# Edge lists counted on two engines, weights folded earlier, and row statistics taken inside neighbouring passes of a graph and feed-forward network

## The chip, the cores and the metric

The kernel runs on one core of a Trainium2 chip, as one program. Its time is the device time in microseconds of one execution. The core has a tensor engine (TensorE, PE in the profile), a vector engine (VectorE, DVE), a scalar engine (ScalarE, ACT), a general engine (GpSimd, POOL) and a sync engine (SyncE, SP), which here only issues transfers. Each runs its own instructions in order; they wait for one another on semaphores. 16 DMA engines move data between DRAM and the core's memory.

## The reference

A network of four blocks over N = 6250 nodes of 256 numbers and E = 100,000 edges, sorted by their target. Each block is added to its input, and each reads the input normalised by row (`_layernorm`). Cut to what matters:

```python
x = x + _L0_gnn_ref(_layernorm(x), edge_index, W, envW, envb)
x = x + _L0_ffn_ref(_layernorm(x)[None], W_fx, b_fx, W_x, b_x, W_slice, b_slice, ...)[0]
x = x + _L1_gnn_ref(_layernorm(x), edge_index, W, a_src, a_dst)
x = x + _L1_ffn_ref(_layernorm(x)[None], W1, b1, Wg, bg, Wd, bd)[0]

# _L0_gnn: two layers, mixture of 4 linear maps per node
    weights = softmax(z @ envW[l] + envb[l])
    agg = _scatter_mean(z[col], row, N)            # row = src, col = dst
    outputs = einsum('nd,kdo->nko', concatenate([agg, z]), W[l]) + z[:, None, :]
    z = relu(einsum('nk,nko->no', weights, outputs))
# _L0_ffn: attention over 64 slices, 8 heads of 64
    slice_weights = softmax((x_mid @ W_slice + b_slice) / clip(temperature, 0.1, 5.0))
# _L1_gnn: graph attention, 8 heads of 32
    h = einsum('ni,hif->hnf', x, W);  s_src = h . a_src;  s_dst = h . a_dst
    ea = exp(leaky(s_src[src] + s_dst[dst]) - m[dst])
    out = segment_sum(hn[src] * ea / (segment_sum(ea)[dst] + 1e-8))
# _L1_ffn: gate over 8 experts, each node goes to its best one
    H = gelu(xf @ W1 + b1);  probs = softmax(H @ Wg + bg);  assign = argmax(probs)
    out = probs[assign] * (H @ Wd[assign] + bd[assign])
```

## The kernel before

The nodes are 50 tiles of 128 rows (`NT`, the last is short); `X` holds all of them in the core's memory, 128 partitions by 50 by 256 numbers. In the mixture it is also called `Z` and holds the mixture's current values. The program is a row of blocks (`with nc.Block()`, or `run_block`, L855), and each ends in a barrier of all engines. What each block's engines do is written out by hand, engine by engine. The order of an engine's work is the order of the code; a `Chain` makes an instruction wait for the one before it on the same engine where it needs its result, and `wait_from` waits for another engine.

**Load** (`constants`, L218). SyncE loads the two edge arrays as `keys[q]` of 128 partitions by 784 numbers: one transfer of 127 rows, one of the short last row. Behind them on the same queue comes `x`, 6.1 MB in one transfer.

**Edge tables** (`edge_tables`, L263). The edges are sorted by source tile. An edge's tile, its list, is `bucket`. The 784 columns are handled as two parts of 392. VectorE counts for each of 49 lists how many edges each partition has (`count_part`: an equality mask whose sum goes to `count`), TensorE adds the counts over partitions (`totals`, L432), and VectorE ranks every edge in its list: `mask_bucket`, `rank_bucket` (a running sum from the list's start), `take_ranks` (a predicated copy into `pos`). `locate` turns positions into a slot and a chunk. Then in the placing loop (`for j in range(PCOLS)`, 392 columns) VectorE makes a one-hot row of the chunk times the value (`to_chunks`, L169), ScalarE makes eight one-hot columns of the slot at a time (`slots`, L187 and L189), and TensorE multiplies the two into a bank of sums (`place`, L196). A matmul on 4-byte numbers is two passes. Between columns VectorE also measures the rows of `X` for the first norm (`measure_row`, every seventh column), counts the lists of part 1 (every fourth column), and from column 204 on ranks a list of part 1 every three columns (`FIRST_RANK`, `RANK_EVERY`). Behind the loop it counts the 50 lists by target (`count_dst`), locates part 1, takes the borders of the targets, and unpacks part 0. ScalarE normalises `X` in place behind its last one-hot columns (L428), and SyncE stores the normalised rows in two halves for the gather.

**Mixtures** (`mixture`, `gather_sum`). Per layer, GpSimd gathers rows by indirect transfers, TensorE sums them by one-hot matrices, and the mixture's passes run over the tiles (beside the gathers, or alone for the last pass at layer 1, the part with `last_part`, where VectorE adds the mixed tile to `x`, which is read again: L763, L775).

**Slice attention** (`slice_attention`, L996). A first block loads and folds the weights of the slice logits: the columns of `W_x` of each head are transposed, multiplied with `W_slice` and divided by the temperature into `logit_w` and `logit_b`, and measures all rows of `X` (`row_norm`). The slice pass then runs over the tiles: VectorE stages a normalised tile (L1093), TensorE transposes it, ScalarE copies it to `sl_zT` (L1136), TensorE multiplies it with `logit_w` (L1183), VectorE adds the bias (L1100) and takes the maximum off, ScalarE takes the exponential (L1144), VectorE divides by the sum, TensorE sums the tile into the slices. Then come the attention over slices and a pass that adds the result back to `X` (L1353).

**Graph attention** (`graph_attention`, L1366). The projection block measures the rows, clears the sums `acc` (128 by 50 by 264 numbers), folds `a_src` and `a_dst` into the weights as `wall`, and multiplies each tile (L1486). The edge pass gathers rows and adds into `acc`. A block of its own (L1896 to L1918) then divides `acc` by the sums of its weights (`den`) and adds it to `X`, ten tiles in an instruction.

**Routed network** (`routed_network`). The gate block measures the rows (`row_norm`, "ln3"), then `hidden` (L1939) runs 50 tiles: VectorE stages a tile (L2054), TensorE transposes it (L2002) and multiplies it with `W1` (L2016), ScalarE takes gelu, TensorE makes the gates, VectorE adds the bias (L2062). SyncE issues the gate's weights and then the eight experts' (`wd`, L2084). Routing and the experts follow.

## Time and profile before

| | us |
|---|---|
| runs | 5800.53, 5802.69, 5800.92 |
| median | 5800.92 |
| the profiled execution | 5797.5 |
| its span | 5795.7 |

Over the span TensorE is busy for 4336.6 us (75%), VectorE for 3370.2 (58%), GpSimd for 2589.7 (45%) and ScalarE for 2345.2 (40%). Read as one number, the share says that TensorE bounds the program. Since the program is a row of blocks with barriers, it has to be read block by block (busy us in each stretch):

| stretch, us | what runs | PE | DVE | ACT | clock |
|---|---|---|---|---|---|
| 0 to 51 | load | 0 | 2.8 | 0 | |
| 51 to 184 | lists and ranks of part 0 | 0 | 127.3 | 0 | |
| 184 to 566 | placing loop, counts by target | 315.0 | 356.2 | 200.8 | 0.94 |
| 614 to 3052 | gathers and passes of the mixtures | 1912 | 1317 | | 0.89 to 0.94 |
| 3052 to 3246 | last pass of the mixture | 184.9 | 118.5 | | |
| 3246 to 3295 | slice weights, row statistics | 14.1 | 26.5 | | 0.50 |
| 3295 to 3563 | slice pass | 220.1 | 191.4 | 69.0 | 0.98 |
| 3705 to 3823 | projection of the graph attention | 69.9 | 67.4 | | 0.81 |
| 3823 to 4934 | edge pass | 806 | 870 | | 0.66 |
| 4934 to 4992 | division, sum, row statistics | 0 | 52.3 | | |
| 4992 to 5276 | gate pass | 281.4 | | | |
| 5276 to 5796 | routing and experts | 409 | | | |

The clock is TensorE's granted clock as a share of full speed. Where an engine fills its stretch, it sets the length. Where none does, the waits inside one tile's round tell the limit. Where TensorE's column is zero or small, the stretch is a seam between passes.

### The profile page before, as it was taken

To read this page: it belongs to the slowest core of one execution; us is meant where nothing else is said; L and a number is where in the kernel's file an instruction comes from. 1 tells how busy PE (TensorE), PEld (TensorE's weight loads), DVE (VectorE), ACT (ScalarE), POOL (GpSimd) and SP (SyncE) were. 2 spreads that over 40 slices of the span, in tenths; PEclk is the share of its full clock that TensorE was granted. 3 is DMA by queue.
4 is the path that set the end of the run, shared out by engine and by line. 5 is a ranking of instruction groups with operands and counts; after the bars stand their busy time and mean duration, and the time that the engine had idled before them with its cause. 6 is when DMAs were issued, how large, how long until landed. Compare 5 with 4: busy or idle time off the path is not lost. (4 is left out here: it accounts for less than half of the span.)

```text
span 5795.7 us, 79483 instructions
## 1 busy us (share of the span) xinstructions
PE 4336.6 (75%) x17851; PEld 2944.8 (51%) x17852; DVE 3370.2 (58%) x8334; ACT 2345.2 (40%) x6701; POOL 2589.7 (45%) x2713
## 2 busy tenths in 40 slices
PE   0795699888869767676769687757777777594899
PEld 0332455555544444444444354535555555594898
DVE  6999666656545544444435575548888888412222
ACT  0454576644432343434431121245555554243333
POOL 0000577777760477777770000047777775003111
PEclk9998899999989898989879798876666666797999
DMA  1001333443351233343351000045555553201110
GB/s 55 0 1 51 108 105 106 102 109 106 106 95 37 88 106 106 105 107 106 105 98 43 16 0 10 21 131 148 149 148 148 148 148 108 73 0 43 35 34 31
DMA packets 222323, 468.63 MB, mean 81 GB/s; under 512 B 67311, under 2 KB 119632, under 8 KB 221838
## 3 DMA queue, kind: packets, MB, share of 16 engines
q0 software_dynamic: 129840, 360.73, 23.2%
q1 hardware_dynamic: 92126, 104.18, 5.6%
q14 instruction: 260, 2.13, 0.1%
q8 instruction: 97, 1.59, 0.1%
HBM read 427.46 MB, written 37.90 MB: 80 GB/s over the span
## 5 line engine op out<-in xcount | busy, mean ns | idle before, releaser
L916 POOL DMA_INDIRECT sum_rows<-z_rows,row_of x1760 | 1667.3, 947 | 785.4 <-issue 336.3
L1541 POOL DMA_INDIRECT ge_rows<-h_rows,row x832 | 810.6, 974 | 1043.1 <-POOLq L857 789.9
L969 PE MATMUL banks<-sum_rows,sum_place 128*128 128x257 f32 x1760 | 570.0, 441 | 495.0 <-DMA sum_rows<-z_rows,row_of 312.5
L196 PE MATMUL bank<-to_chunk,to_slot 128*128 128x440 f32 x1568 | 667.2, 540 | 120.1 <-ACT to_slot L189 100.3
L945 ACT ACTIVATE sum_place<-iota_row,local_key 128x128 f32<-128x128 f32 x1760 | 536.2, 387 | 489.2 <-PE bank L969 489.2
L969 PEld LDWEIGHTS banks<-sum_rows,sum_place 128*128 128x128 f32 x1760 | 335.5, 208 | 783.0 <-DMA sum_rows<-z_rows,row_of 398.3
L933 DVE TENSOR_TENSOR A<-banks,A 128x257 f32 x880 | 374.7, 426 | 543.4 <-PE banks L969 431.2
L1598 PE MATMUL bank<-ge_rows,ge_place 128*128 128x264 f32 x1664 | 654.0, 552 | 4.0 <-DVE acc L1805 2.3
L969 PE MATMUL bank<-sum_rows,sum_place 128*128 128x257 f32 x1760 | 562.7, 435 | 1.4 <-DVE A L933 0.7
L933 DVE TENSOR_TENSOR A<-bank,A 128x257 f32 x880 | 374.6, 426 | 237.7 <-PE bank L969 137.4
L1598 PEld LDWEIGHTS bank<-ge_rows,ge_place 128*128 128x128 f32 x1664 | 433.3, 278 | 103.7 <-issue 14.2
L1805 DVE TENSOR_TENSOR acc<-bank,acc 128x264 f32 x832 | 354.7, 426 | 202.8 <-PE bank L1598 147.8
L969 PEld LDWEIGHTS bank<-sum_rows,sum_place 128*128 128x128 f32 x1760 | 371.2, 217 | 168.4 <-issue 70.2
L196 PEld LDWEIGHTS bank<-to_chunk,to_slot 128*128 128x128 f32 x1568 | 290.1, 190 | 312.6 <-ACT to_slot L189 103.1
L763 DVE SCALAR_TENSOR_TENSOR X<-bank,mix,X 128x256 f32<-128x256 f32 (+1 forms) x600 | 290.2, 484 | 250.4 <-PE bank L840 221.4
L169 DVE TENSOR_SCALAR to_chunk<-step_row,chunk_of,value 128x440 f32<-128x440 f32 x784 | 394.5, 506 | 23.9 <-PE bank L196 23.5
L840 PE MATMUL bank<-own_W,own_zT 128*128 128x512 f32 x800 | 375.1, 612 | 0.0
L187 ACT ACTIVATE to_slot<-iota_row,less_slot 128x128 f32<-128x128 f32 x784 | 238.9, 387 | 261.1 <-DVE less_slot L367 130.6
L947 ACT ACTIVATE sum_place<-sum_place,ones 128x1024 f32<-128x1024 f32 x220 | 252.6, 1148 | 7.3
L1638 ACT ACTIVATE ge_place<-iota_row,key 128x128 f32<-128x128 f32 x832 | 253.8, 388 | 0.0
L1786 DVE TENSOR_TENSOR ge_rows<-ge_rows,bank 128x1056 f32<-128x1056 f32 x208 | 251.2, 1226 | 3.4 <-ACT bank L1654 3.4
L796 ACT COPY own_zT<-bank 128x256 f32<-128x256 f32 x100 | 37.2, 372 | 527.1 <-PE bank L825 527.1
(398 smaller groups left out, 6291.8 us busy)
## 6 DMA issues: line engine op xcount, KB each, us to landing
sum_rows<-z_rows,row_of POOLq DMA_INDIRECT x1760, 2.7
ge_key_row<-key_rows SPq DMA_DIRECT2D x52, 512.0 KB
ge_tables<-run_tables SPq DMA_DIRECT2D x416, 32.0 KB
ge_rows<-h_rows,row POOLq DMA_INDIRECT x832
wd<-in_L_ffn_Wd SPq DMA_DIRECT2D x8, 1024.0 KB
ex_rows<-routed_rows SPq DMA_DIRECT2D x56, 130.5 KB, 2.1
h_rows<-ga_new SPq DMA_DIRECT2D x50, 136.0 KB
z_rows<-X SPq DMA_DIRECT2D x2, 3200.0 KB, 10.9
```

The source lines that it names most:

```text
L169: dve.tensor_scalar(to_chunk[:, n % GROUP, :], step_row[:, :], chunk_of[:, q, j:j + 1], value[:, n:n + 1], ALU.is_equal, ALU.mult).then_in ...
L196: pe.matmul(sort_banks[q][:, 0:PSTEPS], to_slot[:, n // GROUP % LAPS, n % GROUP, :], to_chunk[:, n % GROUP, :], start=(j == 0), stop=(j == ...
L763: ins = dve.scalar_tensor_tensor(out=z, in0=product_banks[u][k // 2][:, (k % 2) * D:(k % 2 + 1) * D], scalar=mix[:, ds(t, 1), k:k + 1].rea ...
L840: mm = pe.matmul(product_banks[u][h][:, :], zT[:, u, k, :], W0[:, k, 2 * h:2 * h + 2, :].rearrange("p k d -> p (k d)"), start=(k == 0), st ...
L916: pool.indirect_dma_start(out=ring_rows[:, slot, 0:D], out_offset=None, in_=g["z_rows"][layer][:, :], in_offset=bass.IndirectOffsetOnAxis( ...
L933: dve.tensor_tensor(here, sums[k % 4][:, 0:D + 1], here, ALU.add).then_inc(adds, 1)
L945: act.activation(place[:, half % SLOTS, k, :], g["iota_row"][:, :], ACT.Abs, bias=keys[:, n:n + 1]).then_inc(distances, 1)
L969: pe.matmul(sums[k % 4][:, 0:D + 1], place[:, half % SLOTS, k, :], ring_rows[:, n % (QUADS * QUAD), :], start=True, stop=True).then_inc(su ...
L1541: pool.indirect_dma_start(out=rows[:, u % RING, k, :], out_offset=None, in_=h_rows[:, :], in_offset=bass.IndirectOffsetOnAxis(ap=row_of[:, ...
L1598: pe.matmul(sums[k % 4][:, 0:HW], place[:, u % 2, k, :], rows[:, u % RING, k, 0:HW], start=True, stop=True).then_inc(summed, 1)
L1638: act.activation(place[:, u % 2, k, :], g["iota_row"][:, :], ACT.Abs, bias=local_key[:, n:n + 1]).then_inc(distances, 1)
L1805: dve.tensor_tensor(here, sums[k % 4][:, 0:HW], here, ALU.add).then_inc(adds, 1)
```

## The change

**Load.** Each edge array's transfer of 127 rows becomes one of 112 rows (`SPREAD`) and one of 15; VectorE waits for six transfers instead of four.

**Lists and counts.** VectorE counts lists 0 to 24 of part 0 and keeps each mask for the ranking. ScalarE counts all others with the Sign function and an accumulated sum (`count_above`: the number of edges above a list's border less that below); a list's count is half the difference of two neighbours (`count_between`). ScalarE waits for each of these instructions' end before it tells VectorE and goes on. `locate(0)` waits for the counts of part 1 and by target. In the placing loop the counting is gone, and the ranking of part 1 starts at column 60, a list every six columns. The counts by target behind the loop are gone.

**Folded weights.** `slice_weights`, a new function, folds the slice weights inside the edge tables block: SyncE loads ahead of its other work, TensorE and ScalarE fold behind the totals and the counts and ahead of the first placing. `logit_w` and `logit_b` are kept from there. The same transposes and products as before; the copies and the scaling are ScalarE's. The fold of `a_src` and `a_dst` is done by VectorE at the end of the slice pass and goes through DRAM (`wall_dram`) to the projection block. `acc` is cleared by GpSimd.

**Statistics.** The last pass of the mixture and the pass that adds the slices back each measure the tile before (`measure_kept`, one `bn_stats` row), and the mean and deviation are closed at the start of the slice pass and at the end of the add-back. In the slice pass ScalarE copies the next tile's `sl_zT` ahead of the exponential.

**Division, sum, third statistics.** The block at L1896 and the norm at the gate block's start are gone. The gate block's VectorE makes the denominators, divides, adds and measures six tiles, closes their statistics and starts the pass; 14 tiles follow in the rounds 0 to 3, 30 in the rounds 4 to 17 (`borders`, `FINISH_AT`). VectorE's and ScalarE's loops of the pass are unrolled. ScalarE takes a square root after rounds 3 and 17, which changes its function table and changes it back.

```diff
-                sp.dma_start(keys[q][0:P - 1, :], a[0:(P - 1) * COLS].rearrange("(p j) -> p j", j=COLS)).then_inc(edges_loaded, 16)
+                for low, high in ((0, SPREAD), (SPREAD, P - 1)):
+                    sp.dma_start(keys[q][low:high, :], a[low * COLS:high * COLS].rearrange("(p j) -> p j", j=COLS)).then_inc(edges_loaded, 16)
...
-    FIRST_COUNT, FIRST_RANK, RANK_EVERY = 4, 204, 3
+    FIRST_RANK, RANK_EVERY = 60, 6
...
+            folding["sync"](sp)
...
-            dve.wait_ge(g["edges_loaded"], 64)
+            dve.wait_ge(g["edges_loaded"], 96)
...
+            def count_kept(b):
+                dve.tensor_scalar(mask_kept[:, b, :], bucket[0][:, 0:PCOLS], iota_row[:, b:b + 1], 0.0, ALU.is_equal, ALU.add,
+                                  accum_out=count[:, 0, b:b + 1]).then_inc(counted[0], 1)
+
+            def mask_of(q, b):
+                return mask_kept[:, b, :] if q == 0 and b < SHARED else mask[:, b % 2, :]
+
+            def count_between(q, low, high):
+                dve.wait_ge(above_counted[q], NT - low)
+                ch.link(dve.tensor_tensor(count[:, q, low:high], above[:, q, low:high], above[:, q, low + 1:high + 1], ALU.subtract))
+                dve.tensor_scalar(count[:, q, low:high], count[:, q, low:high], 0.5, None, ALU.mult).then_inc(counted[q], 1)
...
             def locate(q):
                 ch.wait()
+                if q == 0:
+                    count_between(1, 0, NT - 1)
+                    count_between(PARTS, 0, NT)
...
+            for b in range(SHARED):
+                count_kept(b)
+            count_between(0, SHARED, NT - 1)
+            first_chunks(0)
+            dve.wait_ge(counted[0], SHARED)
+            folding["vector"](dve)
             for b in range(NT - 1):
-                count_part(0, b)
-            first_chunks(0)
-            for b in range(NT - 1):
-                mask_bucket(0, b)
-                rank_bucket(b)
+                if b >= SHARED:
+                    mask_bucket(0, b)
+                rank_bucket(0, b)
                 take_ranks(0, b)
...
-                if j % FIRST_COUNT == 0 and j < FIRST_COUNT * (NT - 1):
-                    count_part(1, j // FIRST_COUNT)
...
-            for b in range(NT):
-                count_dst(b)
...
+            def count_above(q, b, n):
+                wide = COLS if q == PARTS else PCOLS
+                keys_of = bucket[1][:, :] if q == PARTS else bucket[0][:, q * PCOLS:(q + 1) * PCOLS]
+                if n >= 2:
+                    act.wait_ge(signs_made, n - 1)
+                act.activation(signs[:, n % 2, 0:wide], keys_of, ACT.Sign, bias=less_half[:, b:b + 1],
+                               accum_out=above[:, q, b:b + 1]).then_inc(signs_made, 1)
+                act.wait_ge(signs_made, n + 1)
+                act.sem_inc(above_counted[q], 1)
+
+            act.wait_ge(buckets_ready, 1)
+            for n in range(NT - SHARED):
+                count_above(0, SHARED + n, n)
+            for q in range(1, PARTS + 1):
+                for b in range(NT):
+                    count_above(q, b, NT - SHARED + (q - 1) * NT + b)
+            folding["scalar"](act)
...
+            folding["tensor"](pe)
...
+def measure_kept(g, dve, t, measured):
+
+    dve.bn_stats(row(g["kept_norm"][0], t), row(g["X"], t)).then_inc(measured, 1)
...
+        if last_part and (not isinstance(t, int) or t > 0):
+            dve.wait_ge(mixed, t + MIXED_AHEAD)
+            measure_kept(g, dve, t - 1, measured)
...
+    mean, rstd, _, finish_norm, norm_scalar = row_norm(g, c, "ln1", in_parts=True, kept=g["kept_norm"])
...
+            fold = Chain(dve, ga_own)
+            for k in range(2):
+                fold.step(dve.tensor_copy(wall[:, k, 0:H1 * F1], w_ga[:, k, :, :].rearrange("p h f -> p (h f)")))
+                for q in range(2):
+                    fold.link(dve.tensor_tensor(wa[:, k, :, :], w_ga[:, k, :, :], av[:, q, :, :], ALU.mult))
+                    at_col = H1 * F1 + q * H1
+                    fold.link(dve.tensor_reduce(wall[:, k, at_col:at_col + H1], wa[:, k, :, :], AX.X, ALU.add))
+            dve.sem_inc(ga_folded, 1)
...
+                wait_from(act, logits, t - 1)
...
+                if not number or t < last:
+                    zt(t + 1, (slot + 1) % 2)
                 wait_from(act, exp_in, t + 1)
                 act.activation(lg[:, slot % 2, :], lg[:, slot % 2, :], ACT.Exp).then_inc(exp_out, 1)
-                if not number or t < last:
-                    zt(t + 1, (slot + 1) % 2)
...
+                if not isinstance(t, int) or t > 0:
+                    dve.wait_ge(added, t + 1)
+                    measure_kept(g, dve, t - 1, measured)
...
+            finish_norm2(dve)
...
+        def gpsimd(pool):
+            pool.memset(acc[:, :, :], 0.0).then_inc(cleared, 1)
...
+            sp.dma_start(wall[:, :, :], g["wall_dram"][:, :, :]).then_inc(wall_in, 16)
...
-            norm_vector(dve)
-            ch.link(dve.scalar_tensor_tensor(out=shift[:, :], in0=mean[:, :], scalar=-1.0, in1=rstd[:, :], op0=ALU.mult, op1=ALU.mult))
-            dve.sem_inc(shifted, 1)
-            dve.memset(acc[:, :, :], 0.0)
...
-            dve.wait_ge(loaded, 112)
...
-            with dve.Fori(0, NT // many) as i:
-                ch.enter(i * 2 + start)
-                tiles = ds(i * many, many)
-                ch.link(dve.tensor_tensor(out_rows[:, :, :].rearrange("p t (h f) -> p t h f", f=F1), blocks[:, tiles, :, 0:F1],
-                                          den[:, tiles, :].unsqueeze(3).broadcast_to([P, many, H1, F1]), ALU.mult))
-                ch.link(dve.tensor_tensor(X[:, tiles, :], X[:, tiles, :], out_rows[:, :, :], ALU.add))
...
+            if beside is not None:
+                beside["vector_first"](dve, t)
             if not isinstance(t, int) or t + 2 < count:
                 stage_of(t + 2, *after(slot, lap, 2))
+            if beside is not None:
+                beside["vector"](dve, t)
...
+        borders = (0, 6, 20, NT)
+        FINISH_AT = (3, 17)
...
+        def add_row(dve, t):
+            if t >= 2:
+                dve.wait_ge(row_added, t - 1)
+            dve.tensor_tensor(weighed_rows[:, t % 2, :].rearrange("p (h f) -> p h f", f=F1), blocks[:, t, :, 0:F1],
+                              den[:, t, :].unsqueeze(2).broadcast_to([P, H1, F1]), ALU.mult).then_inc(row_weighed, 1)
+            dve.wait_ge(row_weighed, t + 1)
+            dve.tensor_tensor(X[:, t, :], X[:, t, :], weighed_rows[:, t % 2, :], ALU.add).then_inc(row_added, 1)
+
+        def measure_row(dve, t):
+            dve.wait_ge(row_added, t + 1)
+            dve.bn_stats(stats[:, t, :], X[:, t, :]).then_inc(measured, 1)
...
+            rows_to(dve, 0, borders[1])
+            finish_batch(dve, 0)
+            invert_batch(dve, 0)
```

ScalarE at the start of the edge tables block, before. `to_slot` are the one-hot columns.

```order
L187 ACT_TABLE_LOAD
L187 ACTIVATE to_slot<-iota_row,less_slot 128x128 x8
L189 ACTIVATE to_slot<-to_slot,ones 128x1024
L187 ACTIVATE to_slot<-iota_row,less_slot 128x128 x8
L189 ACTIVATE to_slot<-to_slot,ones 128x1024
```

And of the changed kernel, where `signs` and `above` belong to the counting and `wxT`, `logit_w`, `logit_b` to the slice weights:

```order
L453 ACT_TABLE_LOAD
L453 ACTIVATE signs,above<-bucket,less_half 128x392 x75
L453 ACTIVATE signs,above<-bucket,less_half 128x784 x50
L1107 COPY wxT<-bank 64x512 x4
L1112 ACTIVATE logit_w<-bank,tb 128x64 x16
L1112 ACTIVATE logit_b<-bank,tb 128x64 x8
L196 ACTIVATE to_slot<-iota_row,less_slot 128x128 x8
L198 ACTIVATE to_slot<-to_slot,ones 128x1024
```

125 counting instructions and 28 of the folding stand ahead of the first one-hot column.

ScalarE in the first tiles of the slice pass, before:

```order
L1136 COPY sl_zT<-bank7 128x256
L1144 ACT_TABLE_LOAD
L1144 ACTIVATE sl_lg<-sl_lg 128x512
L1136 COPY sl_zT<-bank7 128x256
L1144 ACTIVATE sl_lg<-sl_lg 128x512
```

and of the changed kernel:

```order
L679 ACT_TABLE_LOAD
L679 ACTIVATE kept_rstd<-kept_var,eps_ln 128x50
L1222 COPY sl_zT<-bank7 128x256 x2
L1232 ACT_TABLE_LOAD
L1232 ACTIVATE sl_lg<-sl_lg 128x512
L1222 COPY sl_zT<-bank7 128x256
L1232 ACTIVATE sl_lg<-sl_lg 128x512
```

The copy for the next tile has moved from behind the exponential to ahead of it, and the root of the statistics is in this block.

VectorE at the start of the gate pass, before. `fa_rows` is a staged tile, `gates` the result of the tile before.

```order
L623 SCALAR_TENSOR_TENSOR ln3_var<-ln3_var,ln3_apart 128x50
L625 RECIPROCAL ln3_rstd<-ln3_rstd 128x50
L2054 TENSOR_SCALAR fa_rows<-X,ln3_mean,ln3_rstd 128x256 x4
L2062 TENSOR_TENSOR gates<-bank6,bg 128x8
L2054 TENSOR_SCALAR fa_rows<-X,ln3_mean,ln3_rstd 128x256
```

and of the changed kernel, with `gx_rows` a tile of divided sums:

```order
L2185 RECIPROCAL ln3_rstd<-ln3_rstd 128x6
L2128 TENSOR_SCALAR fa_rows<-X,ln3_mean,ln3_rstd 128x256 x3
L2151 TENSOR_TENSOR gx_rows<-acc,gx_den 128x256
L2154 TENSOR_TENSOR X<-X,gx_rows 128x256
L2151 TENSOR_TENSOR gx_rows<-acc,gx_den 128x256
L2154 TENSOR_TENSOR X<-X,gx_rows 128x256
L2158 BN_STATS ln3_stats<-X 128x6
L2151 TENSOR_TENSOR gx_rows<-acc,gx_den 128x256
L2154 TENSOR_TENSOR X<-X,gx_rows 128x256
L2158 BN_STATS ln3_stats<-X 128x6 x2
L2128 TENSOR_SCALAR fa_rows<-X,ln3_mean,ln3_rstd 128x256
```

Three to four tiles of division, sum and statistics stand between two staged tiles.

## Rows read from the trace of the kernel before

**Rows 1.** Busy by stretch; columns: window, us, each engine (instructions), PEclk, DMA, GB/s.
```profile
337.00:485.00 148.00, 132.13 (x302) 48.74 (x301) 148.00 (x315) 65.98 (x163) 0.00 (x0) 1.00 0.00 0
3400.00:3500.00 100.00, 83.59 (x345) 53.39 (x343) 74.95 (x135) 26.47 (x58) 0.00 (x0) 1.00 0.00 0
5100.00:5200.00 100.00, 100.00 (x898) 100.00 (x898) 10.43 (x36) 45.35 (x161) 0.00 (x0) 1.00 0.00 0
```

**Rows 2.** DMA view of the first 60 us, in 40 slices of 1.5 us.
```profile
GB/s 0 2 17 27 25 27 25 23 25 25 25 25 26 25 25 25 72 337 298 357 342 338 336 337 330 335 346 348 326 109 24 25 24 25 38 46 25 337 214 21
```

**Rows 3.** Timeline: start us, us, engine line op, [idle before <-releaser]; the load.
```profile
24.52 26.10 SPq L260 DMA_DIRECT2D X<-in_x  x1
...
51.16 0.89 DVE L320 TENSOR_SCALAR bucket_i<-keys 128x784 int32<-128x784 int32 x1 [47.24 <-PEq L224]
```

**Rows 4.** Timeline of VectorE and TensorE: totals, ranking, first placed column.
```profile
86.41 0.21 DVE L344 TENSOR_SCALAR total_i<-banks 128x50 int32<-128x50 f32 x1 [1.19 <-PE banks L435]
...
88.47 1.04 DVE L357 TENSOR_TENSOR_SCAN bank<-mask,base 128x392 f32<-128x392 uint16 x1
...
90.38 1.04 DVE L357 TENSOR_TENSOR_SCAN bank<-mask,base 128x392 f32<-128x392 uint16 x1
...
186.65 1.10 PE L196 MATMUL bank<-to_chunk,to_slot 128*128 128x440 f32 x1 [100.28 <-ACT to_slot L189]
```

**Rows 5.** Groups by line: count | busy us, mean ns | idle before; ScalarE's one-hot columns.
```profile
L187 ACT ACTIVATE to_slot<-iota_row,less_slot 128x128 f32<-128x128 f32 x784 | 238.9, 387 | 261.1 <-DVE less_slot L367 130.6 <-PE bank L196 130.5
...
L189 ACT ACTIVATE to_slot<-to_slot,ones 128x1024 f32<-128x1024 f32 x98 | 112.6, 1149 | 3.3
```

**Rows 6.** Timeline: a cast behind a wait, and reading an accumulator.
```profile
574.42 0.34 DVE L526 CAST keys_bf<-rows_f 128x128 bf16<-128x128 f32 x1 [0.18 <-DVE ends L521]
...
1208.76 0.18 ACT L802 ACTIVATION_READ_ACCUMULATOR own_ex<-own_lg,own_col 128x1 f32 x1
```

**Rows 7.** Timeline: column 204 of the placing loop, normalising, the block's last row.
```profile
336.66 0.51 DVE L169 TENSOR_SCALAR to_chunk<-step_row,chunk_of,value 128x440 f32<-128x440 f32 x1
...
504.00 24.66 ACT L428 ACTIVATE X<-X,ln_shift,ln_rstd 128x256 f32<-128x256 f32 x50
...
565.64 0.39 DVE L180 TENSOR_SCALAR local_key<-sorted_i 128x440 f32<-128x440 int32 x1
```

**Rows 8.** DMA issues of the page: count, KB each, us from issue to landing.
```profile
z_rows<-X SPq DMA_DIRECT2D x2, 3200.0 KB, 10.9
```

**Rows 9.** Timeline: end of the first mixture, a fold, start of the slice pass.
```profile
3245.01 0.42 DVE L775 SCALAR_TENSOR_TENSOR X<-X,agg_x_in 128x256 f32<-128x256 f32 x1
...
3260.36 7.09 PE L1042 MATMUL bank<-ws,wxT 64*128 64x64 f32 x32 [2.64 <-DVE wxT L1057]
...
3295.69 0.41 DVE L1093 TENSOR_SCALAR sl_stage<-X,ln_mean,ln_rstd 128x256 f32<-128x256 f32 x1
```

**Rows 10.** Slice pass: one line's view (min/median/max ns, first to last start); timeline.
```profile
L1100 DVE TENSOR_TENSOR sl_lg<-banks,logit_b x49: 690/691/692, 3302.6 to 3554.8; 128x512 f32<-128x512 f32 x49
...
3401.32 1.98 PE L1183 MATMUL banks<-logit_w,sl_zT 128*128 128x512 f32 x4 [0.83 <-ACT sl_zT L1136]
```

**Rows 11.** Timeline: VectorE in the mixture's last pass and in the add-back.
```profile
3210.41 2.33 DVE L763 SCALAR_TENSOR_TENSOR X<-banks,mix,X 128x256 f32 x4 [0.86 <-PE banks L840]
...
3627.55 0.42 DVE L1353 TENSOR_TENSOR X<-banks,X 128x256 f32 x1 [0.84 <-PE banks L1342]
```

**Rows 12.** Timeline: start of the graph attention's projection, its first product.
```profile
3705.29 1.28 ACT L629 ACT_TABLE_LOAD   x1 [4.70 <-PEq L80]
...
3747.07 2.18 PE L1486 MATMUL banks<-ga_wall,ga_zT 128*128 128x272 f32 x4
```

**Rows 13.** Timeline: the division, expert weights' issue, the gate pass's first transposes.
```profile
4934.75 0.53 DVE L1908 TENSOR_SCALAR gx_den<-acc 128x400 f32<-128x400 f32 x1 [0.33 <-PEq L857]
...
4978.09 17.56 SPq L2084 DMA_DIRECT2D wd<-in_L_ffn_Wd  x8
...
4992.55 0.66 PE L2002 MATMUL bank<-ident,fa_rows 128*128 128x128 f32 x2 [60.19 <-DMA wd<-in_L_ffn_Wd]
```

356 lines of the change are left out of this document (217 added, 139 removed).

## Prediction

> **What bounds the kernel now.** I read the busy share by stretches first [rows 1]. The program is a row of stages with barriers between them, so each stage has its own limit, and a shorter stage shortens the span by the same amount. In the placing loop of the edge tables (337 to 485 us) VectorE is busy for 148.0 of 148 us. In the slice pass no engine is full. In the gate pass TensorE is busy for 100 of 100 us and VectorE for a tenth. The clock was granted at 1.00 (2.4 GHz) in all three, so the work is not held by the clock there. The gather stages of the two mixtures and the edge pass, some 3500 us together, keep their code, and I carry them over unchanged. What is left are the seams: the load of the edge lists, the lists and counts, the slice weights, three row statistics, and the last division. I work each from timeline rows, in the order of the program. The sum is made against the profiled execution (5797.5 us, span 5795.7 us), which lies 3.4 us under the median of the runs, 5800.92.
>
> **The load.** For the first 24 us the queues move 25 GB/s, and 337 GB/s once the big load of x runs [rows 2]. A tile of 127 rows thus moves at a fraction of what a tile of 128 rows gets. SyncE's issue of the last piece of x takes 26.10 us and returns at 50.62; VectorE's first work on the edges is at 51.16 [rows 3]. Both index arrays are 778 KB: 31 us at 25 GB/s, then a sixteenth of x (6.3 MB) at the same 25 GB/s, 15.7 us, plus start: 50. So one queue carries it all. With 112 rows spread, the arrays take 2.3 us at 337 GB/s, x 18.2 us, and some 5 us of issue and latency: the stage ends near 25. **Gain 26 us** (bounds 20 and 40: the issue of the last piece might return when queue space is free rather than when x has nearly landed). The Trainium skill, "DMA: Bandwidth & Descriptors", section on why a DMA increments its semaphore by 16, says that 127 partitions go to one engine and counts divisible by 16 to sixteen; the rate above agrees. The same page's table of choices says that two transfers to disjoint halves of the partitions are not worth it, because they serialize. By that rule alone the 26 us would be nought; it becomes a rival below.
>
> **Lists and counts.** Let S be VectorE's first instruction on the edges (51.16 before). Before: 49 lists are counted by 86.41 including a wait for the totals of 1.19, ranking takes 1.91 us per list (90.38 less 88.47), and TensorE places its first column at 186.65 [rows 4], which is S+135.5.
> After, ScalarE counts 25 lists of part 0, all 50 of part 1 and all 50 by target. Its price isn't in the trace as such. An ACTIVATE with a bias column is 387 ns for 128 numbers and 1149 ns for 1024 [rows 5], so 0.61 us for 392 and 0.94 for 784. Reading the accumulator is 0.18, and a gap that holds a wait, a signal and a wait was 0.18 on VectorE [rows 6]. With 0.09 of overlap into the reading: 0.87 and 1.20 us. The bounds are 0.70/1.03 (nothing for the gap) and 1.05/1.40 (twice the gap). Then 75 x 0.87 + 50 x 1.20 = 125 us from S+3, so S+128.3. VectorE meanwhile counts 25 lists (14 us), waits for ScalarE's 25 (S+24.8), takes totals and starts (3.4), widens a bias (0.9), ranks 24 lists at 1.91 and 25 without their mask at 1.71: S+117.7. Its `locate(0)` now waits for the counts by target, so **ScalarE is late, by 10.6 us**.
> Behind the counts ScalarE walks the folding of the slice weights hand in hand with a TensorE at 1.2 GHz: 32 matmuls of this fold took 7.09 us [rows 9]. Copies 1.2, transposes 1.9, copies 1.2, 32 passes 7.1, 32 passes 7.1 (the bias now as 16 matmuls, two passes each), eight scalings 2.1: 20.5 us; the first one-hot group 3.6. First placing at S+152.4, **17 us later** than before relative to S.
>
> **The placing loop** runs 331 us before (186.65 to 518, as worked out here). Up to 336.66 [rows 7] 204 columns take 150.0 us, 0.735 each: TensorE's own pace. Then VectorE, which also ranks a list every three columns, needs 3.03 us per three (148 us for 147), and the last 41 run at 0.735 again. After, the in-loop counts are gone (they were hidden) and a list comes every six columns: 6.06 less one list of 1.65 = 4.41 us against 4.42 for TensorE. So the loop is 60 x 0.735 + 2.3 for the starts + 49 x 4.45 + 38 x 0.735 = 292 us: **39 us shorter**, TensorE's end at S+444.5.
> **Its tail.** Before, 48 us of counting by target stand behind the loop and VectorE ends at 566.0 = S+514.9. They hide ScalarE's 24.66 us of normalising from 504.00 [rows 7] and the store of the second half, 10.9 us [rows 8]. After, these two are late: last one-hots 17.7 before TensorE's end + 3.6, + 24.7, + 0.4 + 10.9 = S+466.5. So of the 48 us removed 22 come back as cover lost; **the whole block gives 48 us**.
>
> **The first mixture's last pass.** VectorE is idle for 0.86 us of each tile, waiting for TensorE [rows 11]; one more 128x256 row (0.42 us) and its wait fit. Only the last tile's shows: +0.6.
> **The slice weights' stage goes.** From VectorE's last row at 3245.01 to the first staged row at 3295.69 are 50.7 us [rows 9]. What stays is a barrier (1.6), ten small operations of 0.21 to 0.4 (2.4, by the small row in [rows 4]) and the first of the pass: 5.4. **Gain 45 us.**
> **The slice pass** takes (3554.8 - 3302.6)/48 = 5.25 us a tile, and TensorE waits 0.83 us in each for `sl_zT` [rows 10], which ScalarE copies behind an exponential that waits for VectorE. After, the copy stands ahead of it. By the window [rows 1] TensorE is busy 0.836 x 5.25 = 4.39 us, VectorE 3.94 plus waits on its own results, about 4.2. I take 4.35: 48 x 0.90 = **gain 43 us**; bounds 0 (VectorE's chain keeps the beat) and 50 (4.2).
> At its end VectorE folds the attention weights, ten rows of up to 0.42 (4 us), and the result goes out by DMA (3): the tail grows from 3 to 7, **+4**.
> **Adding the slices back** leaves VectorE 0.84 us idle per tile [rows 11], which covers one row of statistics; the closing chain is behind the loop: +3.3.
> **Projection of the graph attention.** The stage opens at 3705.29, the first product is at 3747.07 [rows 12]. Ahead of it stand the statistics, the clearing of the sums and the fold. After, it needs only the folded weights, 272 KB: 3.4 us is my estimate, 10.9 us for 3200 KB the upper bound [rows 8]. **Gain 38 us** (at least 31). The clearing of 13200 numbers a row moves to GpSimd, unpriced there; at the 0.85 ns of a ScalarE number [rows 5] it is 11 us, and the 50 tiles of the stage, each with two products of 0.545 us [rows 12] and its transposes, cover at least 55, so it costs nothing below five times that.
>
> **Division, sum, statistics.** Before: 4934.75 to the first transposes at 4992.55 [rows 13], 57.8 us. After: 3.3 for the denominators, six rows at three operations of 0.42 less overlap, 1.2 each = 7.2, then 1.7 for their mean and deviation and 0.5 to the transposes: 12.7. **Gain 45 us.** The gate weights (fully in when the expert weights are issued, 4978.09, 7.5 us into that stage) arrive sooner than that. The other 44 rows run in the gate pass, 3 or 4 a tile in the first four tiles (5.0 us against 5.6) and 2 or 3 later, in VectorE's idle nine tenths. (A tile is 50 matmuls, and 898 run in 100 us [rows 1]: 5.57 us.) Two square roots inside the pass each need the table changed and changed back, 2 x 1.28 us [rows 12]; ScalarE is busy for 45 of 100 us there [rows 1], so idle for 3.0 us a tile, which holds the pair: +0.5 together for what sticks out. The Trainium skill, "ScalarE: Activation LUTs", section on what a table load costs, adds a drain, 2.66 us per change; by it each pair would reach 2.5 us past the cover, 5 us in all. The routing's matrix costs +0.3.
>
> **Sum:** -26 - 48 + 0.6 - 45 - 43 + 4 + 3.3 - 38 - 45 + 0.8 = **-236 us**: profiled 5561, median 5565.
>
> **Rivals.** (A) *The slice pass keeps its beat*, because VectorE's six dependent 128x512 operations set it: 43 us less, 5608. For: VectorE's 4.2 is near the 4.39. Against: 0.83 us of wait per tile has one visible cause. Chance 0.10. (B) *Counting on ScalarE is dearer*, 1.05/1.40, or the cover in the placing loop fails since its slack is 0.01 us a group: +25 to +30, 5592. For: 125 self-waits in a row. Chance 0.15. (C) *The spread gives nothing*, since the loads queue anyway: 5591. Against: 25 versus 337 GB/s [rows 2]. Chance 0.04. The Trainium skill's rule of the disjoint halves, on the same page, would give this time. (D) *Cheaper than priced*: 0.70/1.03 puts ScalarE level with VectorE (-11), the first barrier opens early (-10), TensorE stays at 2.4 GHz over the short seams (-6): 5538. Chance 0.12. (E) *Slower*: in the placing loop TensorE is held at 1.2 GHz, now that its predecessor is a stop-and-go fold. 784 matmuls at 0.735 instead of 0.37 add 287 us: 5852. It turns the change into a loss if more than 82% of the loop runs so. Against: the loop had the full clock after a longer pause. Chance 0.02. (F) *It doesn't do what it says*: the rows put into the gate pass delay the staged rows of TensorE by 1 us in each of 50 tiles: 5615. Chance 0.03.
>
> **How the numbers follow.** The forecast, 5565 with 5548 to 5585 of its own, has 0.54. The range takes in D, B and A's edge: 5535 to 5608, some 0.83. A measurement of this kernel can tell about 0.2%, 11.6 us, from no change; all cases but E lie far below. Faster 0.97, same 0.01, slower 0.02.
>
> **What would show it.** VectorE's first edge instruction near 25 us; ScalarE's counting rows 0.87 and 1.20 apart and VectorE waiting about 10 us on them; the placing loop 292 us; the block's end set by the store; the slice pass at 4.35 a tile; the first product of the projection 3.4 us after its stage opens; first gate transposes 12.7 us after the edge pass; gate pass still 5.57 a tile. Wrong by tens of us if the counting rows exceed 1.05, if the slice pass stays at 5.2, or if an untouched stage moves.

## The result and the profile after

| | before, us | after, us |
|---|---|---|
| median of four runs | 5801.81 | 5556.31 |
| profiled execution | 5797.5 | 5556.16 |
| its span | 5795.7 | 5554.3 |

The ratio is 0.9577, with a 95% interval of 0.9565 to 0.9589. The span is 241.4 us shorter. The prediction was 236 us less in the profiled execution and 5565 as a median; its forecast's own range was 5548 to 5585, and the range over the rivals 5535 to 5608.

First the busy time by stretch, with the placing loop, the slice pass and the gate pass of the changed kernel. The columns are those of [rows 1].

```profile
220.00:420.00 200.00, 200.00 (x543) 102.94 (x542) 200.00 (x447) 122.26 (x306) 0.00 (x0) 1.00 0.00 1
3280.00:3380.00 100.00, 98.44 (x419) 65.45 (x418) 90.84 (x165) 34.43 (x70) 0.00 (x0) 1.00 0.00 0
4850.00:4950.00 100.00, 99.82 (x896) 99.73 (x895) 11.13 (x47) 47.96 (x163) 0.00 (x0) 1.00 0.00 0
4750.00:4850.00 100.00, 98.32 (x863) 97.99 (x864) 56.27 (x171) 48.69 (x162) 0.00 (x0) 0.98 0.24 79
```

The same for the first 100 us of the gate pass in the kernel before:

```profile
4993.00:5093.00 100.00, 98.20 (x863) 97.76 (x863) 9.47 (x34) 45.90 (x159) 0.00 (x0) 0.98 0.14 48
```

In the placing loop TensorE and VectorE are now both full, where VectorE was alone in [rows 1]. In the slice pass TensorE went from 83.6 to 98.4. The window from 4850 lies behind the division and shows the gate pass as full as before. The one from 4750 holds the division: VectorE is busy for 56.27 us there instead of 9.47, and TensorE for 98.32 us against 98.20.

The load, in the DMA view of the first 60 us (40 slices) and in the timeline (start us, us, engine line op, idle before and its releaser):

```profile
GB/s 0 29 254 206 252 337 357 354 349 347 348 350 350 345 349 347 360 195 382 148 39 8 0 0 0 0 0 5 0 0 0 0 0 0 0 0 0 0 0 0
...
4.57 15.61 SPq L270 DMA_DIRECT2D X<-in_x  x1
20.73 0.89 DVE L338 TENSOR_SCALAR bucket_i<-keys 128x784 int32<-128x784 int32 x1 [16.82 <-PEq L233]
```

The long stretch at 25 GB/s of [rows 2] is gone. The issue of the last piece of x starts at 4.57 instead of 24.52 and returns after 15.61 us instead of 26.10 [rows 3].

The edge tables block, in the timeline:

```profile
23.75 0.62 ACT L453 ACTIVATE signs<-bucket,less_half 128x392 bf16<-128x392 bf16 x1 [1.78 <-DVEq L341]
...
24.28 0.19 ACT L453 ACTIVATION_READ_ACCUMULATOR signs<-bucket,less_half 128x1 f32 x1
...
24.58 0.62 ACT L453 ACTIVATE signs<-bucket,less_half 128x392 bf16<-128x392 bf16 x1
...
142.10 0.95 ACT L453 ACTIVATE signs<-bucket,less_half 128x784 bf16<-128x784 bf16 x1
142.96 0.18 ACT L453 ACTIVATION_READ_ACCUMULATOR signs<-bucket,less_half 128x1 f32 x1
143.26 0.95 ACT L453 ACTIVATE signs<-bucket,less_half 128x784 bf16<-128x784 bf16 x1
...
144.38 0.21 DVE L362 TENSOR_TENSOR count<-above 128x50 f32<-128x50 f32 x1 [6.87 <-ACTq L456]
...
148.59 7.09 PE L1094 MATMUL bank<-ws,wxT 64*128 64x64 f32 x32 [1.15 <-ACT wxT L1107]
...
165.34 1.75 ACT L1112 ACTIVATE logit_b<-bank,tb 128x64 f32<-128x64 f32 x8 [7.88 <-PE bank L1100]
...
170.80 2.57 PE L205 MATMUL bank<-to_chunk,to_slot 128*128 128x440 f32 x3 [5.50 <-ACT to_slot L198]
...
449.48 24.67 ACT L471 ACTIVATE X<-X,ln_shift,ln_rstd 128x256 f32<-128x256 f32 x50
...
463.41 0.32 PE L477 MATMUL banks<-count,ones 128*128 128x50 f32 x2
...
474.18 0.38 SPq L330 DMA_DIRECT2D z_rows<-X  x1
...
485.54 0.06 DVE L535 MEMSET outside<- 1x2 f32 x1 [17.60 <-PEq L317]
```

A ScalarE count repeats after 24.58 - 23.75 = 0.83 us for 392 numbers and after 1.16 for 784. VectorE waits 6.87 us for the last one. The folding follows, the first column is placed at 170.80, and the loop ends at 463.4. Then VectorE is idle for 17.60 us while ScalarE normalises and the store lands.

The seams behind it, in the timeline, and the slice pass by its own line (min/median/max ns, first to last start):

```profile
3171.83 0.42 DVE L833 SCALAR_TENSOR_TENSOR X<-X,agg_x_in 128x256 f32<-128x256 f32 x1
...
3177.37 0.41 DVE L1169 TENSOR_SCALAR sl_stage<-X,kept_mean,kept_rstd 128x256 f32<-128x256 f32 x1
...
3544.20 11.10 POOL L1492 MEMSET acc<- 128x13200 f32 x1 [587.04 <-POOLq L81]
...
3547.42 2.02 PE L1568 MATMUL banks<-ga_wall,ga_zT 128*128 128x272 f32 x4
...
4736.66 0.52 DVE L2213 TENSOR_SCALAR gx_den<-acc 128x400 f32<-128x400 f32 x1 [1.01 <-PEq L81]
...
4749.05 0.66 PE L2076 MATMUL bank<-ident,fa_rows 128*128 128x128 f32 x2 [15.46 <-DMA wd<-in_L_ffn_Wd]
```

```profile
L1176 DVE TENSOR_TENSOR sl_lg<-banks,logit_b x49: 683/692/693, 3184.7 to 3388.5; 128x512 f32<-128x512 f32 x49
```

The end of the mixture to the slice pass takes 5.5 us instead of 50.7 [rows 9], division to first transposes 12.4 instead of 57.8 [rows 13]. A tile of the slice pass takes 203.8/48 = 4.25 us instead of 5.25 [rows 10]. The releaser `wd` of the last TensorE row is misleading, as it is in [rows 13]: the expert weights' issue is only the last semaphore seen. The rows that TensorE transposes are staged at 4748.49, behind the statistics.

Where the 241.4 us are, from the same marks in both timelines:

| part | predicted | measured |
|---|---|---|
| load, to the first edge instruction | -26 | -30.4 |
| edge tables block | -48 | -50.4 |
| tables behind it, to the first gather | 0 | +2.3 |
| gathers of the mixtures, to the last pass | 0 | +5.3 |
| last pass and seam to the slice pass | -44.4 | -44.7 |
| slice pass | -43 | -48.4 |
| its tail and the attention over slices | +4 | +2.5 |
| add-back pass and seam to the projection's products | -34.7 | -35.9 |
| projection, edge pass, its barrier | 0 | +1.6 |
| division and seam to the gate pass | -45 | -45.4 |
| gate pass, routing, experts | +0.8 | +2.1 |

### The profile page after: what moved, and what is told of

Its sections match the earlier page's. It is cut to its first block and busy times, and to the rows that moved or that the text cites. A ratio compares the mean times of both kernels' runs of the same rounds, so it can differ in the third digit from the quotient of the medians.

```text
span 5554.3 us, 79144 instructions
## 1 busy us (share of the span) xinstructions
PE 4313.3 (78%) x17867; PEld 2951.0 (53%) x17868; DVE 3268.4 (59%) x8169; ACT 2469.8 (44%) x6985; POOL 2601.6 (47%) x2714
## 5 line engine op out<-in xcount | busy, mean ns | idle before, releaser
L205 PE MATMUL bank<-to_chunk,to_slot 128*128 128x440 f32 x1568 | 647.1, 535 | 7.6 <-ACT to_slot L198 7.6
L1887 DVE TENSOR_TENSOR acc<-bank,acc 128x264 f32 x832 | 354.8, 426 | 203.0 <-PE bank L1680 150.1
## 6 DMA issues: line engine op xcount, KB each, us to landing
wd<-in_L_ffn_Wd SPq DMA_DIRECT2D x8, 1024.0 KB, 12.4
```

The costliest lines, as they stand in the source:

```text
L205: pe.matmul(sort_banks[q][:, 0:PSTEPS], to_slot[:, n // GROUP % LAPS, n % GROUP, :], to_chunk[:, n % GROUP, :], start=(j == 0), stop=(j == ...
L1887: dve.tensor_tensor(here, sums[k % 4][:, 0:HW], here, ALU.add).then_inc(adds, 1)
```

## The experiments

The kernel before took 5801.8 us beside the changed kernel and 5797.3, 5794.6 and 5795.0 us beside the variants, 7 us apart. So I compare ratios to the kernel before as it ran beside each variant, on the same chip, and take parts of us from the traces. One hundredth of a ratio is 58 us. The changed kernel's ratio is 0.9577.

### Does the row count or the split decide the load?

```diff
-SPREAD = 112
+SPREAD = 113
```

> The changed kernel with one number altered: each edge array is loaded as 113 rows and 14 rows instead of 112 and 15. It is still two transfers. My theory: the number of rows of one transfer decides how many DMA engines carry it, and 113, like 127, is carried by one. The arrays then move at 25 GB/s (113 of 127 rows, 28 us), x behind them on the same engine, and VectorE's first edge instruction comes at 45 to 51 us instead of 20.7: 5581 to 5587 us. Rival: it is the splitting in two that brought the gain. Then the start stays at 21 us and the time at 5556.

Ratio 0.9626, 0.0049 or 28 us over the changed kernel (5581.3 us). DMA view of the first 60 us and timeline:

```profile
GB/s 0 4 17 27 52 27 25 25 25 25 25 53 25 27 135 371 258 348 343 338 333 334 339 339 347 350 296 78 25 24 24 28 40 178 226 190 356 32 18 0
...
21.15 25.91 SPq L270 DMA_DIRECT2D X<-in_x  x1
47.60 0.89 DVE L338 TENSOR_SCALAR bucket_i<-keys 128x784 int32<-128x784 int32 x1 [43.69 <-PEq L233]
```

One row more in one transfer and one less in the other bring back the 25 GB/s. The edge work starts at 47.60, inside my 45 to 51. The split alone is thus worth at most 3.6 us (51.16 in the kernel before). From 5 to 19 us the mean busy share of the 16 DMA engines is 0.06 in the kernel before, which is one sixteenth, and 0.09 here. With 112 rows, where x already runs behind the arrays in that stretch, the share is full.

```diff
-SPREAD = 112
+SPREAD = 100
```

> The changed kernel with each edge array loaded as 100 rows and 27 rows. My theory, from the Trainium skill, DMA: Bandwidth & Descriptors, section on why a DMA increments its semaphore by 16: the largest divisor up to 16 counts, so 100 rows go to 10 engines and 27 rows to 9. The start of the edge work moves from 20.7 us by at most 3 us, and the time is 5556 to 5560. Rival: only a multiple of 16 is fast. Then 100 rows move at 25 GB/s, the start lies near 45 us, and the time is about 5580.

Ratio 0.9581, 2 us over the changed kernel, 5555.0 us. The timeline:

```profile
4.30 15.43 SPq L270 DMA_DIRECT2D X<-in_x  x1
20.29 0.89 DVE L338 TENSOR_SCALAR bucket_i<-keys 128x784 int32<-128x784 int32 x1 [16.38 <-PEq L233]
```

The start is at 20.29, as early as with 112 rows. So 100 is fast, although it is no multiple of 16, and 113 is slow. That is what the Trainium skill, "DMA: Bandwidth & Descriptors", section on why a DMA increments its semaphore by 16, says of divisors, and it speaks against the rival that only multiples of 16 are fast. The number of engines that a transfer of 100 rows used can't be read from the trace, since x runs behind it. By the same page's rule on disjoint halves the split would be worth nothing. The runs agree, within 3.6 us, for 113 rows and not for 112 and 100, so that rule leaves the row count out.

The spread alone, put on the kernel before:

```diff
-                sp.dma_start(keys[q][0:P - 1, :], a[0:(P - 1) * COLS].rearrange("(p j) -> p j", j=COLS)).then_inc(edges_loaded, 16)
+                for low, high in ((0, SPREAD), (SPREAD, P - 1)):
+                    sp.dma_start(keys[q][low:high, :], a[low * COLS:high * COLS].rearrange("(p j) -> p j", j=COLS)).then_inc(edges_loaded, 16)
...
-            dve.wait_ge(g["edges_loaded"], 64)
+            dve.wait_ge(g["edges_loaded"], 96)
```

> The kernel before with one part of the change alone: the edge arrays loaded as 112 and 15 rows. My theory: the load's gain stands by itself and carries through every later barrier, since the first block is a stage of its own: 30 us less than the kernel before, a ratio of 0.9948. Rival: with the old order the edge work then waits for something else at the start (x, or the constants), and less than 20 us are left, a ratio over 0.9965. It also shows how long the gathers take with the old code on this chip: 2436.5 us from the first gather to the last sum in the profile before, 2440.5 to 2441.8 in four profiles of the changed kernel and its variants, which I hold for a difference of the executions and not of the code.

Ratio 0.9947 (0.9927 to 0.9966), 31 us less, and the trace has the first edge instruction at 21.56. The load's gain stands by itself. On the gathers the same trace answers too: the old code took 2434 us there (from 585.7 to 3019.8), the changed kernel once more 2442 (534.7 to 2976.8), and the variant with moved counts below 2436 (494.4 to 2930.3). The kernel of `rows_12` below has the changed kernel's code up to the gate pass, and it took 2435.9 us (533.66 to 2969.56). The changed code is on both sides of the difference, so I take the +5.3 us of the table for spread between executions. It agrees that the second trace of the changed kernel comes from an execution of 5555.0 us whose three neighbours took 5547.8 to 5549.8. The eleven traces of the changed kernel and its variants lie between 2435.4 and 2442.5 us and the two of the old code at 2436.4 and 2434.1, so a share of the new code of some us isn't excluded.

### The slice pass: the order of one copy

```diff
-                if not number or t < last:
-                    zt(t + 1, (slot + 1) % 2)
                 wait_from(act, exp_in, t + 1)
                 act.activation(lg[:, slot % 2, :], lg[:, slot % 2, :], ACT.Exp).then_inc(exp_out, 1)
+                if not number or t < last:
+                    zt(t + 1, (slot + 1) % 2)
```

> The changed kernel, but in the slice pass ScalarE copies the next tile's transposed rows behind the exponential again, as before. My theory: this order alone made the 1.0 us a tile. The pass returns to 5.25 us a tile, 48 x 1.0 = 48 us more: 5604 us. Rival: part of the gain is from elsewhere (statistics gone, another alignment of the engines); then the pitch ends between 4.3 and 5.0 and the time between 5560 and 5590.

Ratio 0.966, 48 us over the changed kernel (5600.8 us). The line's view:

```profile
L1176 DVE TENSOR_TENSOR sl_lg<-banks,logit_b x49: 690/691/693, 3180.3 to 3433.1; 128x512 f32<-128x512 f32 x49
```

252.8/48 = 5.27 us a tile, the old beat. The whole gain of the pass is this order. TensorE's window (columns of [rows 1]) is the old one too:

```profile
3280.00:3380.00 100.00, 83.82 (x345) 53.65 (x344) 74.75 (x135) 26.22 (x58) 0.00 (x0) 1.00 0.00 0
```

### The placing loop: counting or spacing?

```diff
-    FIRST_RANK, RANK_EVERY = 60, 6
+    FIRST_RANK, RANK_EVERY = 204, 3
...
-                    elif k == 2:
+                    elif k == 1:
...
-                    elif k == 4:
+                    elif k == 2:
```

> The changed kernel, but the ranking of part 1 starts at column 204 again with a list every three columns. The counting stays out of the loop. My theory: what the placing loop gave back is the spacing of the ranking, not the counting, which was hidden. The loop is then 204 columns at TensorE's pace (150 us), 147 at VectorE's pace of 3.03 us per three (148) and 41 at TensorE's (30), 328 us instead of 292.6: about 5592 us. Rival: the counting in the first 200 columns was what cost; then the loop grows by 10 us or less and the time is under 5567.

Ratio 0.9648, 41 us over the changed kernel, 5594.0 us against 5592 expected. In its trace ScalarE starts to normalise at 487.7 instead of 449.5, 38 us later. The busy time by stretch in the ranking phase:

```profile
325.00:470.00 145.00, 129.12 (x293) 47.01 (x292) 145.00 (x310) 62.39 (x154) 0.00 (x0) 1.00 0.00 0
```

VectorE alone is full again, as in [rows 1]. The counting, which is still out of this loop, was not what held it.

### The counts by target, behind the loop again

```diff
                 if q == 0:
                     count_between(1, 0, NT - 1)
-                    count_between(PARTS, 0, NT)
...
-            for q in range(1, PARTS + 1):
-                for b in range(NT):
-                    count_above(q, b, NT - SHARED + (q - 1) * NT + b)
+            for b in range(NT):
+                count_above(1, b, NT - SHARED + b)
...
+            for b in range(NT):
+                wait_from(dve, counted[PARTS], b - 1)
+                dve.tensor_scalar(mask_all[:, b % 2, :], bucket[1][:, :], iota_row[:, b:b + 1], 0.0, ALU.is_equal, ALU.add,
+                                  accum_out=count[:, PARTS, b:b + 1]).then_inc(counted[PARTS], 1)
             locate(1)
```

> The changed kernel, but the 50 counts by target are VectorE's again, behind the placing loop, as before; ScalarE counts only part 0's second half and part 1. My theory: these counts on ScalarE cost on the path what they give back behind the loop. ScalarE is then done early and the folding is hidden beside VectorE's ranking, so the first placing comes 26 us earlier (at 144 us instead of 170.8), and the loop's end at 437; 47 us of counting follow, and the block ends at 490 instead of 485.5: 5558 to 5563 us. Rival, as a simple sum would have it: the counts behind the loop cost their own 48 us and taking them to ScalarE costs only the 10 us that ScalarE is late; then the time is 5585 to 5600.

Ratio 0.9571, 3.5 us below the changed kernel, which is inside the uncertainty (0.9543 to 0.9598). The trace tells more. Timeline of ScalarE, TensorE and VectorE:

```profile
138.93 2.45 ACT L196 ACTIVATE to_slot<-iota_row,less_slot 128x128 f32<-128x128 f32 x8 [29.60 <-DVE less_slot L393]
...
142.61 1.83 PE L205 MATMUL bank<-to_chunk,to_slot 128*128 128x440 f32 x2 [35.07 <-DVE to_chunk L178]
...
429.12 1.02 DVE L444 TENSOR_SCALAR_CACHE_REDUCE mask_all<-bucket,iota_row 128x784 uint16<-128x784 bf16 x1
...
476.62 0.08 DVE L444 DVE_READ_ACCUMULATOR mask_all<-bucket,iota_row 128x1 f32 x1
...
482.85 0.06 DVE L538 MEMSET outside<- 1x2 f32 x1 [0.35 <-PEq L318]
```

ScalarE is done with counts and folding early and then waits 29.60 us for VectorE. The first column comes 28.2 us earlier. The 50 counts take 47.6 us (429.12 to 476.70), 42.1 of them behind TensorE's last column at 434.6, and cover the normalising. The block ends at 482.9 instead of 485.5. The counts by target on ScalarE, ahead of the loop, therefore gave nothing: behind the loop they hide the normalising and the store, ahead of it they hold up the first column. My theory was right on the mechanism, with the block's end 7 us late: the loop ended 2.4 us before my 437, and VectorE begins the counts 5.4 us before TensorE's last column, where I had put all 47 us behind it.

### Rows inside the gate pass or ahead of it

```diff
-        borders = (0, 6, 20, NT)
+        borders = (0, 12, 20, NT)
```

> The changed kernel, but 12 instead of 6 tiles are divided, added and measured ahead of the gate pass, and 8 instead of 14 in its first four rounds. My theory: ahead of the pass a tile costs 1.2 us and inside it nothing, so the first transposes come 7.2 us later and the pass keeps its 5.58 us a tile: 5563.5 us. Rival: inside the pass the tiles cost as much, by delaying the staged rows; then the time stays at 5556.

Ratio 0.9586, 5 us over. In absolute time, 5555.0, it looks like the rival, but the kernel before took 7 us less beside it, too. The timeline settles it:

```profile
4727.94 0.53 DVE L2213 TENSOR_SCALAR gx_den<-acc 128x400 f32<-128x400 f32 x1 [1.01 <-PEq L81]
...
4747.15 0.66 PE L2076 MATMUL bank<-ident,fa_rows 128*128 128x128 f32 x2 [22.29 <-DVE fa_rows L2128]
```

From the denominators to the first transposes it is 19.2 us instead of 12.4: six tiles at 1.14 us each. The pass itself, first to last transpose, is 274.7 us in this kernel and in the changed one, 274.0 before. Inside the pass a tile of division costs nothing that can be seen.

### Moving what ScalarE does ahead of the loop

Two variants follow from the readings above. In the first, the folding is interleaved with the counts of part 1 and the counts by target stand in the loop. `folding["scalar_steps"]` gives the five steps of the folding one by one.

```diff
-            for q in range(1, PARTS + 1):
-                for b in range(NT):
-                    count_above(q, b, NT - SHARED + (q - 1) * NT + b)
-            folding["scalar"](act)
+            fold_at = dict(zip((5, 9, 20, 24, 38), folding["scalar_steps"](act)))
+            for b in range(NT):
+                count_above(1, b, NT - SHARED + b)
+                if b in fold_at:
+                    fold_at[b]()
+            target = 0
             for n in range(PCOLS // so["GROUP"]):
                 so["slots"](act, n)
+                for _ in range(2 if n < 8 else 1):
+                    if target < NT:
+                        count_above(PARTS, target, 2 * NT - SHARED + target)
+                        target += 1
```

> The changed kernel with two moves on ScalarE: its five steps of folding stand between its counts of part 1 instead of behind all counts, and its 50 counts by target stand behind groups of one-hot columns in the placing loop (two behind each of the first eight groups, then one) instead of ahead of it. My theory: ScalarE's 79 us of counting by target and folding leave the path, VectorE's ranking sets the first placing (about 144 us instead of 170.8), and ScalarE's idle 2.3 us in each group of the loop hold a count of 1.16, so the loop keeps 292 us: 5530 us. Rival: the counts make ScalarE late with the one-hot columns, or in the first groups at two counts each it becomes the bound; then the loop grows by up to 50 us, and the time is 5545 to 5580.

Ratio 0.9528, 28 us below the changed kernel, 5521.7 us. The first column is placed at 141.2 and the block ends at 456.15. The loop keeps its length (293.0 us, 292.8 in the changed kernel): ScalarE's group in the loop still has room, as the timeline shows.

```profile
251.18 2.45 ACT L196 ACTIVATE to_slot<-iota_row,less_slot 128x128 f32<-128x128 f32 x8 [1.34 <-PE bank L205]
253.66 1.15 ACT L198 ACTIVATE to_slot<-to_slot,ones 128x1024 f32<-128x1024 f32 x1
254.72 0.93 ACT L453 ACTIVATE signs<-bucket,less_half 128x784 bf16<-128x784 bf16 x1
255.56 0.19 ACT L453 ACTIVATION_READ_ACCUMULATOR signs<-bucket,less_half 128x1 f32 x1
```

In the second, rows are besides measured every sixth column and 40 tiles are normalised between one-hot groups:

```diff
-                if n == 44:
+                if n == 38:
                     norm_scalar(act)
-            act.wait_ge(shifted, 1)
-            for t in range(NT):
+                    act.wait_ge(shifted, 1)
+                if n > 38:
+                    for t in range(4 * (n - 39), 4 * (n - 38)):
+                        act.activation(Z[:, t, :], X[:, t, :], ACT.Identity, bias=shift[:, t:t + 1], scale=rstd[:, t:t + 1]).then_inc(normed, 1)
+            for t in range(40, NT):
                 act.activation(Z[:, t, :], X[:, t, :], ACT.Identity, bias=shift[:, t:t + 1], scale=rstd[:, t:t + 1]).then_inc(normed, 1)
```

> As the kernel before it in this call, and besides the rows are measured every sixth column instead of every seventh, and ScalarE normalises 40 of 50 tiles between its last ten groups of one-hot columns instead of all behind them. My theory: normalising and storing stand bare behind the loop for 22 us, and 16 of them go: 5514 us. Rival: VectorE, which has 0.01 us of slack in six columns, or ScalarE, with four tiles (2 us) in each of the last groups, holds the loop up by 5 to 15 us: 5520 to 5530.

Ratio 0.9504, 42 us below the changed kernel, 5507.8 us. ScalarE's and SyncE's last rows in the block, in the timeline:

```profile
423.76 2.06 ACT L478 ACTIVATE X<-X,ln_shift,ln_rstd 128x256 f32<-128x256 f32 x4
425.73 5.02 ACT L480 ACTIVATE X<-X,ln_shift,ln_rstd 128x256 f32<-128x256 f32 x10
...
430.77 0.38 SPq L330 DMA_DIRECT2D z_rows<-X  x1
```

Normalising ends at 430.8, before TensorE does at 434.7, and the block at 442.1, 14.0 us earlier than in the variant before. What is left behind the loop is the end of the store and, beside it, 4 us of VectorE's own.

The changed kernel and this variant again, side by side on one chip:

> The changed kernel as it is, for a comparison on one chip with the next one. A ratio to the kernel before of 0.9577 +- 0.001.

> The kernel with the counts by target, the folding and most of the normalising moved beside other work, timed again next to the changed kernel: 42 us less than that one, a ratio to the kernel before of 0.9504 +- 0.001.

The changed kernel came to 0.9575 (0.9559 to 0.9591), 5549.6 us, and the variant to 0.9502 (0.9483 to 0.9521), 5507.4 us. The difference is 42.2 us. One of the variant's four executions took 15.2 ms. Nothing in the traces explains it; the other five executions of this kernel lie between 5506.1 and 5508.1, and I leave it open.

## Why the prediction was right, step by step

**The load: right mechanism, 4.4 us too small.** I let the last piece of x take 18.2 us and the start come near 25. Its issue returned after 15.61 us and the start came at 20.73. The terms in error are those of x and of the 5 us of latency beside it.

**Counting on ScalarE: right.** Priced 0.87 and 1.20 us, measured 0.83 and 1.16: the gap behind the reading of the accumulator is 0.11 us, and I had taken 0.18 from a VectorE row [rows 6]. ScalarE was late by 6.9 us, where I said 10.6. Rival B's 1.05 was far off.

**The folding: 2.3 us too cheap.** From the last count to the last scaling it took 22.8 us instead of 20.5. The bias went as 16 small matmuls, two passes each, that took 9.8 us (from 155.48 to 165.31) and not the 7.1 of the 32 passes in [rows 9]. The first placing was at S+150.1, forecast S+152.4.

**The placing loop: right.** 292.6 us measured, 292 forecast (331.4 and 331 in the kernel before). The spacing of the ranks is the cause, as the loop with the old spacing shows. Its cover was lost as said: the block ended at S+464.8, forecast S+466.5, behind 24.67 us of normalising and the store.

**What the prediction passed over in that block.** It booked the 48 us behind the loop as removed and 22 of them as lost cover. The sum was right within 2.4 us, since it took the later start of the loop into account (17 us against the kernel before, 14.6 measured). But it did not set the two against each other: the counts by target on ScalarE, with the folding behind them, delay the first column by 28 us against VectorE's own pace, which is all of the 26 us that were left. The run with the counts behind the loop shows it. From the first edge instruction the block takes 461.9 us with the 47.6 us of counts back on VectorE, 464.8 as changed, and 436.5 with the counts inside the loop.

**The slice pass: right mechanism, 5.4 us too small.** I took TensorE's busy time of [rows 1], 4.39 us a tile, as a floor and 4.35 as the pitch. It came to 4.25, with TensorE busy for 98.4% of it, 4.18 us. With the copy back behind the exponential the same matmuls are busy for 83.8% of 5.27 us, 4.42 us a tile. So part of the old busy time hung on the order of the copy, and it was no floor. VectorE is busy for 3.86 of the 4.25 us, and neither engine has much left. Rival A fell: with VectorE's chain unchanged the beat is 4.25.

**The seams: right within 1.5 us each.** The mixture to the slice pass, the tail, the projection (GpSimd's clearing took 11.10 us beside the products, my 11) and the division (12.4 us against 12.7).

**The gate pass: right.** 274.7 us against 274.0 before, so the two changes of the square root's table and the 44 rows of division cost 0.6 together. The 2.5 us a pair that I worked out from the Trainium skill, "ScalarE: Activation LUTs", section on what a table load costs, did not appear: by it the pass would be 5 us longer. In the timeline one change and the change back, with the root between, hold ScalarE from 4773.52 to 4777.23, 3.7 us; each load takes 1.28 us, and the instruction behind it starts at most 0.02 us later. The 0.3 us for the routing's matrix was worked out from no row; the stretch behind the last transpose took 1.5 us more here, and only 0.2 us more in the run with the counts by target behind the loop, so no run shows the term. Rival F fell with the pass itself and with the run that moved six rows.

**Rivals B to E.** B fell with the counts' price, 0.83 and 1.16 us, and the loop's length. C fell with the start at 20.73, and the runs with 113 and 100 rows show that the row count makes it. D fell too: a count cost 0.83 and 1.16 us instead of 0.70 and 1.03, ScalarE stayed 6.9 us late, and 5556 us is not 5538; its 6 us for the clock over the short seams were worked out from no row. TensorE's clock was granted at 1.00 in the loop, also behind the stop-and-go folding, so E did not come about. No run here forced it.

The total was 5 us off because three terms were too small in size (load, slice pass, block: 12 us together) and small ones by 2, while stages that I had carried over unchanged took 9 us more in this execution. That the two sides nearly cancel in the total is luck; the steps themselves were each foreseen within 6 us.

## What to carry to other kernels

When work is moved to an idle engine, add up what stands on that engine before its next deadline. Here 50 counts left one place where they covered the normalising and the store (22 us stood bare without them) and went to another where they held up the loop, for no gain; put behind each group of the loop, where the engine waits for TensorE anyway, they gave 28 us. The busy share of a pipelined engine is no floor for its pitch, since it can hang on its waits (4.42 and 4.18 us a tile for the same matmuls). And the two transfers here whose row count is prime, 113 and 127, ran at 25 GB/s, while those of 100, 112 and 128 rows did not hold the load up, so look at the divisors before looking at the bytes.

## What the runs showed of the hardware

- 113 rows moved at 25 GB/s for most of the time, 100 and 112 rows with x behind them at 186 to 357; the edge work began at 47.6, 20.3 and 20.7 us.
- ScalarE's Sign with an accumulated sum over bf16 numbers repeats every 0.83 us for 392 numbers and 1.16 us for 784, of which the reading of the accumulator is 0.19 (each count waits here for the end of the one before).
- GpSimd clears 13200 numbers in each of 128 partitions in 11.10 us.
- The gathers of the mixtures, the same code in all kernels, took between 2434 and 2442 us from one execution to the next, and between 2436 and 2442 with the same code up to the gate pass. An effect under 10 us in another stage has to be read from the timeline and not from the total.
